# Attention scores on TensorE's full array: q twice in the stack with zeros in the other head's rows, a ring of 14, and other places for loads and weight rounding

### What does this kernel compute?

```python
# x, ctx: (8, 512, 256); attn_bias: (1, 512, 512); 16 heads of 16; I = 704
q, k, v = (heads of) layernorm(x) @ w_q.T + b_q, ctx @ w_k.T + b_k, ctx @ w_v.T + b_v
scores = einsum('bthd,bshd->bhts', q * 0.25, k) + attn_bias
scores = where(mask, NEG_INF, scores)
x = x + (softmax(scores) @ v) @ w_out.T + b_out
def fp4_linear(x, w):            # both rounded: scale = max|block of 16| / 6, nearest of
    return q(x) @ q(w).T         # 0, 0.5, 1, 1.5, 2, 3, 4, 6, times sign and scale
h = silu(fp4_linear(layernorm(x), w_gate)) * fp4_linear(layernorm(x), w_up)
out = x + fp4_linear(h, w_down)
```

### Which lines change?

The stack gets three slots of three planes instead of four slots of two: q of the first head, q of the second, and k of both. Each q plane holds zeros in the rows of the other head (GpSimd writes the zeros once, at the start), so that each score matmul takes all 128 rows of both operands. The ring goes from 16 to 14 buffers. The load of x for the second batch is issued ahead of the first rows of the stack. Pieces 3 and 4 of the weights are loaded at the end of the batch before the last, piece 5 at the start of the last. The rounding of a piece is divided anew: VectorE the maximum, reciprocal, product and two sums, ScalarE the absolute value, GpSimd the scales and the last product, each a step or two apart.

```diff
@@ -62,7 +62,7 @@
     TILES = 2 * STEPS
     T_LAG = 4
     V_LAG = 8
-    RING = 16
+    RING = 14
     VW = D + 1
     x_v = x.rearrange("b (t p) e -> p (b t) e", p=P)
...
@@ -146,12 +146,14 @@
         qh, ql, kh, kl = q_hl[:, 0, :], q_hl[:, 1, :], k_hl[:, 0, :], k_hl[:, 1, :]
-        stack = sb("stack", [P, 4, 2, 2, S], F32R)
-        q_stack, k_stack = stack[:, :, :, 0, :], stack[:, :, :, 1, :]
+        SLOTS = 3
+        stack = sb("stack", [P, SLOTS, 2, 3, S], F32R)
         planes = nc.dram_tensor("qk_planes", [8, 2, 3, D, S], F32, kind="Internal").ap()
         GU = 2 * I
-        w_gu_high = stack[:, 0:2, :, :, :].rearrange("p a x k s -> p (a x k s)")[:, 0:EC * GU].rearrange("p (c n) -> p c n", c=EC)
+        w_gu_high = stack[:, (2 * N_OCT - 3) % SLOTS, :, :, :].rearrange("p x k s -> p (x k s)")[:, 0:EC * GU].rearrange("p (c n) -> p c n", c=EC)
         w_gu_low = sb("w_gu_low", [P, EC, GU], F32R)
         WPC = 512
...
@@ -338,10 +341,11 @@
         WEIGHTS_AT = {8: (0, M0), 10: (1, M0), 12: (2, M0), 16: (3, M1), 21: (4, M0), 23: (5, M0), 25: (6, M0), 28: (7, M1),
                       31: (8, M0)}
-        WEIGHT_OPS = {(B - 2, 16 + i): i for i in range(12)}
-        WEIGHT_OPS.update({(B - 1, 2 + i): 12 + i for i in range(12)})
-        WEIGHT_OPS.update({(B - 1, 14 + i * 4 // 3): 24 + i for i in range(12)})
-        WEIGHT_POOL = {(b, s + 1): i // 4 for (b, s), i in WEIGHT_OPS.items() if i % 4 == 3}
+        WEIGHT_BEGIN = [(B - 2, 16), (B - 2, 20), (B - 2, 24), (B - 1, 1), (B - 1, 4), (B - 1, 7), (B - 1, 11), (B - 1, 14), (B - 1, 18)]
+        def pieces_at(b, S_, later):
+            return [z for z in range(PIECES) if WEIGHT_BEGIN[z] == (b, S_ - later)]
         def row_tiles(n):
@@ -379,13 +383,13 @@
                 for kk in range(2):
                     for r in range(2):
                         head = 2 * kk + r
-                        eng.dma_start(stack[64 * r + D * i:64 * r + D * (i + 1), 0, kk, qk, :].bitcast(F32),
+                        eng.dma_start(stack[64 * r + D * i:64 * r + D * (i + 1), 0, kk, 2 if qk else r, :].bitcast(F32),
                                       (q_hl, k_hl)[qk][D * head:D * (head + 1), part, :].bitcast(F32)).then_inc(stacked[0], 16)
-        def stacked_count(slot, loads):
-            return 64 * loads + (320 if slot == 0 else 0)
+        def stacked_count(quad):
+            return 64 * (quad // SLOTS + 1) + (320 if quad % SLOTS == 0 else 0)
         @block.sync
         def _(sp):
@@ -436,46 +440,48 @@
             heads = planes.rearrange("(x r) k i d s -> r k (i d) x s", r=2)
-            def stack_quad(o, h, qk):
-                slot = 2 * o + h
+            def stack_quad(m, h, qk):
+                slot = (2 * m + h) % SLOTS
                 for r in range(2):
-                    sp.dma_start(stack[64 * r:64 * r + 48, slot, :, qk, :].bitcast(F32),
+                    sp.dma_start(stack[64 * r:64 * r + 48, slot, :, 2 if qk else r, :].bitcast(F32),
                                  heads[r, qk, :, 2 * h:2 * h + 2]).then_inc(stacked[slot], 16)
-            def stack_octet(m, o):
+            def stack_octet(m):
                 wait(sp, q_plane, 48 * (m + 1))
                 wait(sp, k_plane, 48 * (m + 1))
                 for h in range(2):
-                    wait(sp, score_ready, TILES * (m - 2) + STEPS * (h + 1))
+                    wait(sp, score_ready, STEPS * (2 * m + h - SLOTS + 1))
                     for qk in range(2):
-                        stack_quad(o, h, qk)
-            def planes_free(o, loads):
+                        stack_quad(m, h, qk)
+            def planes_free(m):
                 for h in range(2):
-                    sp.wait_ge(stacked[2 * o + h], stacked_count(2 * o + h, loads))
+                    sp.wait_ge(stacked[(2 * m + h) % SLOTS], stacked_count(2 * m + h))
             def ctx_of(bp):
                 sp.dma_start(ctx_n[:, :, :], ctx_v[:, one(bp)].rearrange("p o t e -> p (o t) e")).then_inc(ctx_in, 16)
+            sp.dma_start(x1[:, NT:2 * NT, :], x_v[:, NT:2 * NT, :]).then_inc(xnext_in, 16)
             sp.wait_ge(k_high, 1)
+            sp.wait_ge(stack_zero, 1)
             first_rows(sp, 1, 0, (0, 2))
             sp.wait_ge(q_high, 1)
             first_rows(sp, 0, 0, (0, 1))
             planes_k(0)
             planes_q(0)
-            sp.dma_start(x1[:, NT:2 * NT, :], x_v[:, NT:2 * NT, :]).then_inc(xnext_in, 16)
             sp.wait_ge(k_plane, 48)
+            sp.wait_ge(stack_zero, 2)
             stack_quad(0, 1, 1)
             sp.wait_ge(q_plane, 48)
             stack_quad(0, 1, 0)
             sp.wait_ge(tc_ready, 2)
             ctx_of(1)
-            planes_free(0, 1)
+            planes_free(0)
             planes_q(1)
             sp.dma_start(x1[:, 2 * NT:ROWS, :], x_v[:, 2 * NT:ROWS, :]).then_inc(xrest_in, 16)
@@ -487,11 +493,15 @@
             def body(b):
                 last = is_last(b)
                 planes_k(2 * b + 1)
-                stack_octet(2 * b + 1, 1)
+                if last:
+                    sp.wait_ge(k_low, N_OCT)
+                    weights_in(range(5, 6))
+                stack_octet(2 * b + 1)
                 if not last:
                     wait(sp, maskneg_ready, b + 1)
                     sp.dma_start(mask_u8[:, :], mask[one(b + 1), :].to_broadcast([P, S])).then_inc(mask_in, 16)
-                    planes_free(1, b + 1)
+                    planes_free(2 * b + 1)
                     planes_q(2 * b + 2)
                     sp.wait_ge(tc_ready, 2 * b + 4)
                     if has_next2(b):
@@ -500,19 +510,20 @@
                         weights_in(range(3))
                     planes_k(2 * b + 2)
-                    stack_octet(2 * b + 2, 0)
+                    stack_octet(2 * b + 2)
                     bias_again(b, 0)
                     bias_again(b, 1)
                     bias_again(b, 2)
-                    planes_free(0, b + 2)
+                    planes_free(2 * b + 2)
                     planes_q(2 * b + 3)
+                    if not has_next2(b):
+                        sp.wait_ge(q_ready, N_OCT)
+                        sp.wait_ge(q_low, N_OCT)
+                        weights_in(range(3, 5))
                     bias_again(b, 3)
                 else:
-                    sp.wait_ge(q_ready, N_OCT)
-                    sp.wait_ge(q_low, N_OCT)
-                    sp.wait_ge(k_low, N_OCT)
-                    weights_in(range(3, PIECES))
+                    weights_in(range(6, PIECES))
             batches(sp, body)
@@ -585,23 +596,27 @@
             def less_max(n, s, r):
-                slot = (2 * s + r) % RING
+                slot = (TILES * n + 2 * s + r) % RING
                 pool.wait_ge(biased, TILES * n + 2 * s + r + 1)
                 pool.tensor_tensor(prob[:, slot, :], prob[:, slot, :], neg_max[:, slot:slot + 1].to_broadcast([P, S]),
                                    ALU.subtract).then_inc(less_pool, 1)
+            def weights_scale(z):
+                pool.wait_ge(gw_max, z + 1)
+                wait(pool, gw_q, z - 3)
+                pool.tensor_scalar(w_s[:, z % 4, :], w_am[:, z % 4, :], -1.0 / 6.0, -MIN_SCALE, ALU.mult, ALU.min)
+                pool.tensor_scalar(w_r[:, z % 4, :], w_am[:, z % 4, :], TIE_DOWN / 6.0, MIN_SCALE, ALU.mult, ALU.max).then_inc(gw_scaled, 1)
             def weights_piece(z):
-                y, t = wq(z), wt(z)
+                y = wq(z).rearrange("p (n k) -> p n k", k=BLOCK)
                 pool.wait_ge(gw_y, z + 1)
-                pool.tensor_tensor(y, y, t, ALU.add).then_inc(gwp_step, 1)
-                pool.wait_ge(gwp_step, 2 * z + 1)
-                pool.tensor_tensor(y, y, t, ALU.subtract).then_inc(gwp_step, 1)
-                pool.wait_ge(gwp_step, 2 * z + 2)
-                y = y.rearrange("p (n k) -> p n k", k=BLOCK)
                 pool.tensor_tensor(y, y, w_s[:, z % 4, :].unsqueeze(2).to_broadcast([P, WPC // BLOCK, BLOCK]), ALU.mult).then_inc(gw_q, 1)
+            pool.memset(stack[:, 0, :, :, :].bitcast(F32), 0.0).then_inc(stack_zero, 1)
             rstd_of(0)
+            pool.memset(stack[:, 1:SLOTS, :, :, :].bitcast(F32), 0.0).then_inc(stack_zero, 1)
             pool.memset(vv, 0.0).then_inc(const_step, 1)
             pool.wait_ge(const_step, 4)
             for o in range(EC):
...
@@ -691,6 +708,13 @@
                 act.wait_ge(oT_ready, m + 1)
                 wait(act, o_ready, m - o)
                 act.activation(oT[:, o, :], src, ACT.Copy).then_inc(oT_taken, 1)
+            def weights_abs(z):
+                act.wait_ge(gw_mul, z + 1)
+                wait(act, gw_y, z if z < 3 else z - 1)
+                act.activation(wt(z), wq(z), ACT.Abs, scale=PULL).then_inc(gw_abs, 1)
             def take_weights(z, bank):
...
@@ -957,29 +984,29 @@
                 dve.tensor_tensor(w_gu_low[:, :, c0:c0 + cols], bank.rearrange("p (c n) -> p c n", c=2)[:, :, 0:cols],
```

(75 more changed lines are left out.)

### Where does the old version spend its time?

The page is one execution under the profiler, slowest core; times in us unless marked ns, Lnnn a source line. Parts: engine busy times, 40 slices in busy tenths (PEclk is TensorE's granted clock), DMA queues, the critical chain, the costliest instruction groups (busy, mean ns, idle before and its releaser), DMA issues.

```text
span 1006.6 us, 20421 instructions
## 1 busy us (share of the span) xinstructions
PE 926.6 (92%) x6740; PEld 661.5 (66%) x6740; DVE 723.3 (72%) x1897; ACT 611.8 (61%) x1139; POOL 483.2 (48%) x466
## 2 busy tenths in 40 slices
PE   5598999999999999999999999489879999999997
PEld 4365666666666666666666665256557888788885
DVE  2567667666666656666665597398669999999995
ACT  3176767767666766766766676277745555555542
POOL 5476856766676685667667568286500000000000
PEclk9599999999999999999999999799999999999999
DMA  5675334342352433444235242510000000000000
GB/s 168 191 203 146 96 76 117 93 109 66 104 137 61 102 105 67 115 106 99 78 92 150 61 96 78 120 30 2 1 2 6 17 22 16 16 16 16 21 16 27
DMA packets 50778, 76.48 MB, mean 76 GB/s; under 512 B 5248, under 2 KB 22016, under 8 KB 50688
## 3 DMA queue, kind: packets, MB, share of 16 engines
q1 hardware_dynamic: 50432, 75.06, 28.8%
q10 hardware_dynamic: 256, 0.26, 0.1%
HBM read 45.16 MB, written 29.36 MB: 74 GB/s over the span
## 4 chain that ended last, share of the span: by engine, by line
PE 78%; DVE 5%; ACT 5%; issue 5%; DMA 2%; SPq 2%; POOL 2%; ACTq 0%; DVEq 0%; POOLq 0%
PE psum L1152 27%; PE psum L1291 11%; PE psum L1245 9%; PE psum L1503 9%; PE psum L1485 4%; PE psum L1487 4%; PE psum L1486 4%; PE psum L1174 4%; PE psum L1207 3%; PE psum L1184 2%; DVE att L1008 2%; ACT att L718 1%; DMA x<-in_x_dram 1%; SPq L382 1%; ACT att L725 1%
## 5 line engine op out<-in xcount | busy, mean ns | idle before, releaser
L1008 DVE CUSTOM_DVE_ANT_0 att<-psum,att 128x512 f32<-128x512 f32 x512 | 337.6, 686 | 210.7 <-PE psum L1245 209.4
L590 POOL TENSOR_TENSOR att<-att,neg_max 128x512 f32<-128x512 f32 x308 | 322.0, 1059 | 225.0 <-DVE neg_max L1008 224.2
L1152 PE MATMUL psum<-ident,att 128*128 128x128 f32 (+1 forms) x2576 | 394.1, 283 | 24.0 <-ACT att L718 11.3
L718 ACT ACTIVATE att<-psum 128x512 f32<-128x512 f32 x512 | 299.8, 596 | 188.5 <-PE psum L1152 187.9
L1152 PEld LDWEIGHTS psum<-ident,att 128*128 128x128 f32 (+1 forms) x2576 | 289.8, 142 | 136.1 <-issue 70.8
L1245 PE MATMUL psum<-stack 48*128 48x512 f32 x512 | 130.0, 503 | 39.1 <-DVE neg_max L1008 32.2
L725 ACT ACTIVATE att<-att,neg_max 128x512 f32<-128x512 f32 x204 | 146.6, 719 | 18.2 <-DVE neg_max L1008 18.2
L1291 PE MATMUL psum<-att 128*32 128x256 f32 x2048 | 125.1, 385 | 0.0
L1245 PEld LDWEIGHTS psum<-stack 48*128 48x128 f32 x512 | 49.1, 185 | 100.3 <-DVE neg_max L1008 51.8
L1503 PE MATMUL psum<-att 128*128 128x256 f32 (+1 forms) x384 | 97.9, 388 | 2.8 <-ACT att L839 2.8
L1291 PEld LDWEIGHTS psum<-att 128*32 128x32 f32 x2048 | 60.4, 110 | 45.6 <-ACT att L718 8.2
(11 more groups left out here) (97 smaller groups left out, 984.5 us busy)
## 6 DMA issues: line engine op xcount, KB each, us to landing
stack<-qk_planes SPq DMA_DIRECT2D x124, 192.0 KB, 5.0
qk_planes<-k_hl SPq DMA_DIRECT2D x48, 256.0 KB
qk_planes<-q_hl SPq DMA_DIRECT2D x48, 256.0 KB
att<-in_fside_1xSxS_dram SPq DMA_DIRECT2D x32, 256.0 KB, 2.8
att<-in_ctx_dram SPq DMA_DIRECT2D x8, 512.0 KB, 6.7
out_dram<-att SPq DMA_DIRECT2D x32, 128.0 KB, 1.7
x<-in_x_dram SPq DMA_DIRECT2D x1, 3072.0 KB, 13.4
x<-in_x_dram SPq DMA_DIRECT2D x2, 512.0 KB, 5.8
```

The lines of the kernel that those rows point to most:

```text
L590: pool.tensor_tensor(prob[:, slot, :], prob[:, slot, :], neg_max[:, slot:slot + 1].to_broadcast([P, S]), ALU.subtract).then_inc(less_pool, 1)
L718: act.activation(probT[:, u % 2, 2 * kk + r, :, (tt % 2) * P:(tt % 2 + 1) * P], src.rearrange("p (c t) -> p c t", c=SC), ACT.Exp, scale=1. ...
L1008: dve.tensor_tensor_reduce(out=prob[:, slot, :], in0=ps_score[:, SCORE_BANK[2 * S_ + r], :], in1=bias_m[:, tt, :], scale=-1.0, scalar=BIG, ...
L1152: return pe.transpose(out_, in_, ident[:, :])
```

### How long did it take before?

| what | before |
|---|---|
| time, median of 3 (lowest to highest) | 1007.13 us (1006.93 to 1008.59) |
| the profiled execution: its time, its span | 1008.37 us, 1006.6 us |
| TensorE matmuls busy | 926.6 us (92%) |
| TensorE weight loads busy | 661.5 us (66%) |
| VectorE busy | 723.3 us (72%) |
| ScalarE busy | 611.8 us (61%) |
| GpSimd busy | 483.2 us (48%) |
| share of TensorE in the chain that ended last | 78% |
| score matmuls (L1245) | 512, 130.0 us busy |
| transposes (L1152) | 2576, 394.1 us busy |
| granted TensorE clock, mean | 0.978 of full |

### What was predicted before the run?

The prediction took TensorE to set the pace through the eight attention batches. From 1007 us it took 15 for scores, 13 for weight loads and 5 for the start, giving 974 us, range 960 to 989.

### What happened to the run time?

Faster: a run takes 2.6% less time than it did.

The changed kernel takes 982.02 us (median of 4 runs, 981.76 to 982.34), against 1007.86 us before in the same comparison: 25.8 us less, a ratio of 0.9743 with a 95% interval of 0.9726 to 0.9759. The profiled execution took 981.9 us and spans 980.1 us.

A forecast was written before the change was run, and what follows sets the result against it.

The forecast's parts named there:

- the loads of three weight pieces: Last batch: VectorE's 16.3 us wait for w_gate and the scores' 13.4 us behind it go nearly whole, 13 us less.
- The scores on the full array: Attention's score matmuls and the transposes behind them: a step falls from 1.02 us to 0.97 or 0.94, 15 us less.
- over 256 steps: Eight attention batches: the shorter score step was counted in all 256 steps, 13 to 20 us, taken as 15.
- The zeros of the stack: Start of the kernel: the memsets fit into GpSimd's idle time before its first sums; no cost was counted.
- The load of x for the second batch: Start: VectorE waits up to 8.9 us for it; issued first, it saves 5 us, as high_q(1) still needs q's planes.
- The rounding: Feed-forward weights, on VectorE: it stays near its length, so the rest of the last batch gains little.
- The ring of 14: Ring of buffers: it still has room over a lag of 8 tiles and costs nothing.

### Why was the prediction right on the whole, and wrong in two of its terms?

The prediction was 974 us, in a range of 960 to 989; the kernel takes 982.02 us. The direction and the largest single cause were right. Two terms were not, and their errors of 7.6 and 8.1 us point the same way; gains that were not counted made up for about half. Without these the time would have been near 990 us, so that it lies in the range is in part luck.

**The main cause, as forecast: the loads of three weight pieces.** Before, SyncE issued pieces 3 to 5 of the feed-forward weights in the last batch, behind the stack's loads, and VectorE, which makes the tiles for the whole pipeline, stood 16.3 us at the first of them; the score matmuls stood 13.4 us behind it. The prediction took 13 us for it. With these loads alone moved in the kernel before, the time fell from 1008.45 to 995.16 us, 13.3 us, and the last batch went from 94.3 to 79.0 us between its first and last score; the whole change brings it to 79.1. In the last batch the scores' waits for VectorE fell from 16.9 to 3.6 us, which is 13.3 of these 15.3 us. The granted clock may give the rest: it is 0.95 on average over the last two batches before, and 1.00 after. Behind the long wait the first pair of scores took 0.79 us, at 1.2 GHz, and one 6 us later 0.50 us, at 2.4 GHz:

```profile
646.33 0.79 PE L1245 MATMUL psum<-stack 48*128 48x512 f32 x2 [13.42 <-DVE neg_max L1008]
...
652.23 0.50 PE L1245 MATMUL psum<-stack 48*128 48x512 f32 x2 [0.53 <-DVE neg_max L1008]
```

**The scores on the full array: 15 us forecast, 7.4 measured.** The forecast took 13 to 20 us, a gain of 0.05 to 0.08 us in each of 256 steps. The mechanism was right. The transposes behind a score pair are through in 0.44 us instead of 0.59, and the pair takes little more, one matmul after the other, than the two side by side took. With the scores put back on 48 rows alone, the kernel took 989.44 us instead of 982.02. What failed is the step "over 256 steps". The gain of a steady batch is 1.53 us, near the 0.05 us x 32 = 1.6 us at the low end of the forecast, but only batches 1 to 5 have it in full and batch 6 half of it, 8.5 us in all. Of these the whole time shows 1 us less, because the other kernel happened to reach its first score 1.3 us sooner, ahead of any score matmul. The last batch takes 79.1 us with or without the full array. The projections of a next batch are gone from it, and TensorE makes up 65% of the chain that ended last there, against 84% in a steady batch, so a shorter step on TensorE turns into waiting. Batch 0 gains nothing either (84.8 us against 84.6). Within the steady batch two errors nearly cancelled: behind transposes the pair takes 0.47 us where 0.53 was taken from the feed-forward stage, and behind the small matmuls with v it takes 0.66, which was not looked at.

The Trainium skill has a rule that bears on it: by "TensorEngine Tiling (Array Packing)", section Key Properties, "Changing tiling mode (not just tile) drains the TensorE". The trace agrees as far as it goes: four transposes on the full array took 0.15 us more behind the 48-row scores than behind other matmuls of the full array (0.59 against 0.44), and the full-array scores take 0.19 us more behind the small matmuls with v, which fill 32 columns, than behind transposes (0.66 against 0.47). The change took the first of these places out of each step. That the extra time is such a drain is not shown by any run.

**The zeros of the stack: nothing forecast, 8.1 us measured.** The failed step is "the memsets fit into GpSimd's idle time before its first sums". They do fit: GpSimd is done at 14.6 us, before it is wanted. But VectorE waits for them. The first of the layer norm's four operations, which takes 0.4 us alone, took 6.33 us, the sum of GpSimd's two memsets beside it (5.22 and 1.11), and the first score came 7.4 us late. Of these the layer norm is 5.2 us; behind TensorE's wait for it, its first transposes and projections took 5.4 us instead of 3.4. With the large memset put behind the four sums of the first bias, where VectorE waits anyway, the first score starts at 26.5 us (26.4 in the kernel before) and the kernel takes 973.88 us. With the load of x put back instead, the operation still takes 6.33 us, so it is not the load. The Trainium skill, "SBUF — State Buffer", section "Who interferes with whom", says of a VectorE operation in a mode with two ports and GpSimd that "Whoever issues first gets the shared pair for the whole instruction; the other fully blocks (not throttle)"; the trace agrees in the block (6.33 us against 0.4), and GpSimd was first, by 0.08 us. That the operation runs in such a mode no run shows. That GpSimd's second memset also went ahead of the waiting operation is read from these durations alone.

**The load of x for the second batch: 5 us forecast, 5.6 measured.** Put back alone, it makes 987.66 us. The reason given was right too: with the load ahead, VectorE waits 4.74 us for the planes of q instead of 8.7 for x. That the size agrees so well is in part luck: batch 0, where the load matters, is 4.6 us shorter with it, and the other 1.6 us of the profiled execution lie behind the last score, beside a second stretch at half the clock.

**The rounding: nothing forecast, 1.7 us measured.** The prediction said that the rounding stays near its length on VectorE and gains little in the rest of the last batch. There it does gain little, 0.2 us. But with the old rounding in the changed kernel the time is 983.74 us: batch 6, where a third of the pieces are rounded, takes 0.7 us more, and what is behind the last score 1.4 us more. The prediction looked at neither.

The parts that were tried one at a time give 7.4 + 13.3 + 5.6 + 1.7 - 8.1 = 19.9 us of the 25.8. Stretch by stretch in the traces they give more. The scores are 8.5 us, the loads of the weights 15.3, the load of x 4.6, the rounding 2.3 and the zeros -8.2, which makes 22.5 us of the 26.5 by which the span shrank. In batch 6 new scores and new rounding together save 3.2 us, 1.7 more than the 0.8 and 0.7 that each costs when put back alone; with either of them a stretch of 3.4 us at half the clock is gone, which costs up to 1.7 us (an estimate: half of 3.4). The 2.3 us left lie in batch 0, where the clock was at half for 22 us before and for 15 after; no run tells which part of the change does that. The ring of 14 was not tried by itself; with it and the old scores a steady batch took 83.35 us, and 83.37 in the kernel before.

### What carries over to other kernels?

Ask of a new operation on GpSimd not only whether GpSimd is free, but what VectorE does beside it: a memset of 5.22 us at the start of the chain cost 8.1 us, and nothing once it ran where VectorE was idle. Take a gain per step only over the steps in which that engine sets the pace, stretch by stretch, and look at each kind of neighbour: the same pair of matmuls took 0.47 us behind one and 0.66 behind another. The cheapest large gain here was the order of the loads: those of three weight pieces, issued earlier, brought 13.3 us.

### What did the runs show of the hardware that was not expected?

- A VectorE operation of 128x256 in fp32 (tensor_scalar, SBUF to SBUF) stood for the whole length of two GpSimd memsets that followed each other: 6.33 us against 5.22 + 1.11. A second case lies at the very start of the changed kernel, where making the negative identity took 2.65 us beside a memset of 2.66, and 0.23 us in the kernel before:

```profile
1.49 2.66 POOL L617 MEMSET stack<- 128x3072 f32 x1
1.57 2.65 DVE L1012 TENSOR_SCALAR neg_ident<-ident 128x128 fp32r<-128x128 f32 x1 [1.57 <-POOL ident L548]
```

- Two score matmuls of 48 rows side by side (0.43 us for both) are hardly faster than two on all 128 rows one after the other (0.47 us behind transposes). On the full array the next matmul starts 0.23 us after one of 512 columns; after two of 48 rows, which start together, it starts 0.43 us later.

- After TensorE had waited 5.2 us for the late layer norm, its next eight projection matmuls took 3.43 us, and 1.74 in the kernel before, which had waited 0.5 us. In the kernel with the load of x put back, where they took 3.43 us too, the granted clock was half from 14.1 to 20.9 us.
